# Packing the last key tile's three passes into two in a split-precision attention kernel

**Profile.** How to read it: one execution, slowest core, us unless ns; L and a number is a source line. 1 busy time by engine, 2 the same in 40 slices (tenths; PEclk the granted TensorE clock), 3 DMA queues, 4 the chain that set the end, 5 groups by cost and what they waited for, 6 DMA issues and landing times.

```text
span 945.1 us, 14703 instructions
## 1 busy us (share of the span) xinstructions
PE 918.7 (97%) x5605; PEld 842.0 (89%) x5605; DVE 629.7 (67%) x832; ACT 518.3 (55%) x595; POOL 417.8 (44%) x553
## 2 busy tenths in 40 slices
PE   6999999998999999999999999999999999999996
PEld 6999988877989999999999999999999999999986
DVE  5634241128677877786778677777778776868767
ACT  4333354447556656655675566466556646656551
POOL 0001011036444844594467356636654675448520
PEclk9999999999999999999999999999999999999998
DMA  8699997775989697979777978798878978895951
GB/s 299 240 376 364 352 363 255 255 211 143 285 209 254 149 264 186 250 158 261 201 229 166 273 201 219 192 274 175 229 208 220 200 232 233 187 228 123 224 92 59
DMA packets 176701, 213.59 MB, mean 226 GB/s; under 512 B 124248, under 2 KB 145286, under 8 KB 174584
## 3 DMA queue, kind: packets, MB, share of 16 engines
q1 hardware_dynamic: 161784, 184.02, 66.4%
q0 software_dynamic: 14848, 28.64, 16.2%
HBM read 110.70 MB, written 42.29 MB: 162 GB/s over the span
## 4 chain that ended last, share of the span: by engine, by line
PE 81%; DVE 8%; ACT 4%; issue 3%; DMA 3%; POOL 0%; SPq 0%; DVEq 0%; ACTq 0%
PE ps L1027 30%; PE ps L1004 28%; PE ps L970 13%; PE ps L984 6%; PE ps L1040 4%; DVE pt_lo L799 4%; DVE den L777 2%; DMA qraw<-q_spill 2%; ACT pt_hi L639 1%; ACT prob L621 1%; DMA land<-in_wk 1%; ACT o_hi L647 0%; PE ps L1089 0%; DVE z L911 0%; ACT eabs L623 0%
## 5 line engine op out<-in xcount | busy, mean ns | idle before, releaser
L1027 PE MATMUL ps<-pt_hi,v_hi 128*128 128x256 f32 (+3 forms) x880 | 255.4, 290 | 6.6 <-DVE pt_lo L799 6.6
L1027 PE MATMUL ps<-pt_hi,v_lo 128*128 128x256 f32 (+3 forms) x880 | 254.0, 289 | 0.0
L1027 PE MATMUL ps<-pt_lo,v_hi 128*128 128x256 f32 (+3 forms) x880 | 253.8, 288 | 0.0
L540 POOL DMA_DIRECT2D pt_lo<-turned x320 | 197.8, 626 | 85.5 <-PE ps L1027 54.8
L621 ACT ACTIVATE prob<-prob,nmin 128x1354 f32<-128x1354 f32 x88 | 125.8, 1429 | 189.2 <-DVE nmin L769 188.4
L1004 PE MATMUL ps<-k_hi,q_hi 128*128 128x512 f32 x528 | 195.0, 369 | 2.0 <-POOL q_lo L498 2.0
L1004 PE MATMUL ps<-k_lo,q_hi 128*128 128x512 f32 x528 | 195.0, 369 | 0.0
L1004 PE MATMUL ps<-k_hi,q_lo 128*128 128x512 f32 x528 | 193.9, 367 | 0.0
L495 POOL TENSOR_TENSOR q_hi<-qraw,zeros 128x256 fp32r<-128x256 f32 x88 | 71.2, 809 | 251.4 <-PE ps L1004 212.5
L1027 PEld LDWEIGHTS ps<-pt_hi,v_hi 128*128 128x128 f32 (+1 forms) x880 | 166.8, 190 | 10.0 <-issue 10.0
L1027 PEld LDWEIGHTS ps<-pt_lo,v_hi 128*128 128x128 f32 (+1 forms) x880 | 166.8, 190 | 0.0
(11 more groups left out here) (96 smaller groups left out, 1259.0 us busy)
## 6 DMA issues: line engine op xcount, KB each, us to landing
edge<-e_spill SPq DMA_DIRECT2D x85, 677.0 KB, 6.2
pt_lo<-turned SPq DMA_DIRECT2D x192, 88.0 KB, 4.9
pt_lo<-turned POOLq DMA_DIRECT2D x192, 88.0 KB, 4.4
kraw<-k_spill SPq DMA_DIRECT2D x8, 1354.0 KB, 8.2
qraw<-q_spill SPq DMA_DIRECT2D x8, 1354.0 KB, 12.1
v_spill<-v_out SPq DMA_DIRECT2D x40, 256.0 KB, 3.6
vraw<-v_spill SPq DMA_DIRECT2D x8, 1280.0 KB
e_spill<-edge SPq DMA_DIRECT2D x11, 677.0 KB, 9.3
```

The lines of the kernel that those rows point to most:

```text
L540: pool.dma_start(dst[SQ * q:SQ * q + SQ, 0:nb, a * WIDE[j]:a * WIDE[j] + w], src[SQ * a:SQ * a + SQ, q:BLOCKS:4, 0:w]).then_inc(moved_last ...
L1027: last = nc.tensor.matmul(o_ps[:, d, 0:c], v2[a][0:rows, k, d * P:(d + 1) * P], p, start=k == 0 and n == 0, stop=k == TILES - 1 and n == 2)
```

**Timings so far.**

- time, median of 3: 947.01 us
- the profiled execution: time, span: 946.91 us, 945.1 us
- TensorE busy: 918.7 us (97%)
- VectorE busy: 629.7 us (67%)
- ScalarE busy: 518.3 us (55%)
- GpSimd busy: 417.8 us (44%)
- granted TensorE clock, mean: 0.995 of full speed
- share of TensorE in the chain that ended last: 81%

**Reference program.**

```python
q = (x @ Wq).reshape(h, n, d)          # n = 1354, d = 256, h = 8
k = (x @ Wk).reshape(h, n, d)
v = (x @ Wv).reshape(h, n, d)
a = jnp.einsum('hnd,hmd->hnm', q, k) * d ** (-0.5)
a = a + adj + adj
a = jax.nn.softmax(jnp.where(adj == 0.0, -1000000.0, a), axis=-1)
a = jnp.where(adj == 0.0, 0.0, a)
out = jnp.einsum('hnm,hmd->hnd', a, v).transpose(1, 0, 2).reshape(n, h * d)
return _layernorm(x + out @ Wout, axis=-1)
```

**Change tried.** The probabilities' tile gets a second copy of its last 10 columns (`REST`), so that the last key tile has rows 74 to 83 equal to rows 64 to 73. For the last key tile, rows 96 to 127 of the high operand take the high weights of keys 0 to 31 of that tile, and those of the low operand the high weights of keys 32 to 63; the value operands get the low values in the rows that belong to them, so two passes give the sum of three. The copies are ScalarE instructions, and one small GpSimd DMA per head. The split of values and Wout moves from GpSimd to ScalarE (high) and VectorE (low). In the last group the second half of the product runs by output half, as do its split and projection; GpSimd instead of VectorE scales row tiles 0 to 7. In head 0 some loads, evacuations and splits change their order.

```diff
+REST = LAST - 2 * SQ
+    v_second = r.put("v_second", [P, D], F32R)
-        LOTS = ((0, 1), (8, 9), (10,), (2, 3), (4, 5), (6, 7))
+        LOTS = ((0, 1), (2, 3), (8, 9), (10,), (4, 5), (6, 7))
 # sync
-                    if t == (5 if h == 0 else 1):
+                    if t == (2 if h == 0 else 1):
                         sp.wait_ge(k_lo, 3 * (h + 1))
                         sp.dma_start(kraw[:, :, :], ...)
 # gpsimd
-                if t in (4, 5) and h > 0:
-                    split_v(h, t - 4)
                 if t == 5:
-                    split_wo(h)
+                    pool.wait_ge(v_copied, 3 * (h + 1))
+                    pool.dma_start(v2[0][LAST:LAST + REST, TILES - 1, :], v2[1][2 * SQ:LAST, TILES - 1, :]
+                                   ).then_inc(v_moved, 16)
...
+            for n, tiles in enumerate((range(4), range(4, LAST_TILES[0]))):
+                pool.wait_ge(rstd_done, n + 1)
+                for t in tiles:
+                    nc.gpsimd.tensor_scalar(z[:, t, :], z[:, t, :], mv[:, t, 0:1], rstd[:, t:t + 1],
+                                            ALU.subtract, ALU.mult).then_inc(z_normed, 1)
 # scalar: normalise(i)
+                nc.scalar.activation(prob[b][:, N:N + REST], prob[b][:, N - REST:N], ACT.Copy).then_inc(doubled, 1)
+            def pack(g):
+                c = COLS[g % GROUPS]
+                act.wait_ge(pt_lo, 2 * g + 2)
+                for n, p in enumerate((pt_hi_t, pt_lo_of(g))):
+                    nc.scalar.activation(p[3 * SQ:P, TILES - 1, 0:c], pt_hi_t[SQ * n:SQ * n + SQ, TILES - 1, 0:c],
+                                         ACT.Copy).then_inc(packed, 1)
+            def values_pack(h):
+                act.wait_ge(v_lo, 2 * h + 2)
+                last_hi, last_lo = (v[:, TILES - 1, :] for v in v2)
+                nc.scalar.activation(v_second[0:3 * SQ, :], last_hi[0:3 * SQ, :], ACT.Copy).then_inc(v_copied, 1)
+                nc.scalar.activation(v_second[3 * SQ:P, :], last_lo[SQ:2 * SQ, :], ACT.Copy).then_inc(v_copied, 1)
+                nc.scalar.activation(last_hi[3 * SQ:P, :], last_lo[0:SQ, :], ACT.Copy).then_inc(v_copied, 1)
+            def wout_high(h):
...
+                nc.scalar.activation(wo2[0][:, :, :], wo_raw[:, :, :], ACT.Copy).then_inc(wo_hi, 1)
 # scalar: for i in range(H * TILES)
+                if t == 5:
+                    values_pack(h)
+                if (t == 1 or t % 2 == 0 and t >= 4) and i > 5 and begun(i) >= 0:
+                    pack(begun(i))
...
                 normalise(i)
+                if t == (2 if h == 0 else 5):
+                    wout_high(h)
 # vector: for i in range(H * TILES)
+                if t in (3, 4) and h > 0:
+                    values_low(h, t - 3)
+                if t == 6 and h > 0:
+                    wout_low(h)
 # tensor
+            def passes(g, k):
+                (v_h, v_l), high, low = (v[:, k, :] for v in v2), pt_hi_t[:, k, :], pt_lo_of(g)[:, k, :]
+                if k == TILES - 1:
+                    return (v_h, high), (v_second, low)
+                return (v_h, high), (v_h, low), (v_l, high)
 # tensor: attend
+                    if k == TILES - 1:
+                        pe.wait_ge(packed, 2 * g + 2)
+                        pe.wait_ge(v_copied, 3 * h + 3)
+                        pe.wait_ge(v_moved, 16 * h + 16)
                     for d in range(DC):
-                        for n, (a, p) in enumerate(((0, high), (0, low), (1, high))):
+                        for n, (v, p) in enumerate(passes(g, k)):
...
+            def attend_last(g):
+                c, (k0, k1) = COLS[-1], HALVES[1]
+                pe.wait_ge(pt_lo, 2 * g + 2)
+                pe.wait_ge(end_lo, 3)
+                pe.wait_ge(packed, 2 * g + 2)
+                for d in range(DC):
+                    for k in range(k0, k1):
+                        for n, (v, p) in enumerate(passes(g, k)):
+                            last = nc.tensor.matmul(o_ps[:, d, 0:c], v[:, d * P:(d + 1) * P], p[:, 0:c],
+                                                    start=False, stop=k == k1 - 1 and n == 1)
+                    last.then_inc(half_done, 1)
...
-            attend(g, HALVES[1][0], TILES)
-            for b in range(3):
-                project_rows(b)
+            attend_last(g)
+            for d in range(DC):
+                for b in range(3):
+                    project_rows(b, d)
```

More of the change, by code:

```diff
@@ L232, in program @@
         summed, rden_ready, normed = sem("summed"), sem("rden_ready"), sem("normed")
-        blocked = sem("blocked")
+        blocked, doubled, packed = sem("blocked"), sem("doubled"), sem("packed")
+        v_copied, v_moved = sem("v_copied"), sem("v_moved")
         end_turned, end_hi, end_lo = sem("end_turned"), sem("end_hi"), sem("end_lo")
@@ L236, in program @@
         moved_last = [sem(f"moved_last{b}") for b in range(2)]
-        pt_hi, pt_lo, av_done = sem("pt_hi"), sem("pt_lo"), sem("av_done")
+        pt_hi, pt_lo, av_done, half_done = sem("pt_hi"), sem("pt_lo"), sem("av_done"), sem("half_done")
         o_hi, o_lo, y_done, y_added = sem("o_hi"), sem("o_lo"), sem("y_done"), sem("y_added")
@@ L240, in program @@
         stat_done, mean_done, std_done, rstd_done = sem("stat_done"), sem("mean_done"), sem("std_done"), sem("rstd_done")
-        z_normed, stored = sem("z_normed"), sem("stored")
+        z_normed, z_last, stored = sem("z_normed"), sem("z_last"), sem("stored")
         def groups():
@@ L299, in end_piece @@
             k0, k1, bank = ENDS[n]
-            rows = min(P, N - k0 * P)
+            rows = min(P, N + REST - k0 * P)
             got = ps[0:rows, bank * BANK:bank * BANK + (k1 - k0) * END_ROWS].rearrange("p (k a i) -> p k a i", a=3, i=SQ)
@@ L446, in _ @@
                 rows = min(P, N - t * P)
-                sp.wait_ge(z_normed, t + 1)
+                if t < LAST_TILES[0]:
+                    sp.wait_ge(z_normed, t + 1)
+                else:
+                    sp.wait_ge(z_last, t - LAST_TILES[0] + 1)
                 sp.dma_start(y[t * P:t * P + rows, :], z[0:rows, t, :]).then_inc(stored, 16)
@@ L498, in split_q @@
                 nc.gpsimd.tensor_tensor(lo, src, hi.bitcast(FP32), ALU.subtract).then_inc(q_ready, 1)
[L500 to L515, removed]
             split_q(0)
@@ L630, in normalise @@
                                      ).then_inc(normed, 1)
+                act.wait_ge(normed, i + 1)
+                if i >= 2:
+                    act.wait_ge(blocked, i - 1)
+                else:
+                    act.wait_ge(prob_clear, 2)
+                nc.scalar.activation(prob[b][:, N:N + REST], prob[b][:, N - REST:N], ACT.Copy).then_inc(doubled, 1)
[11 more added lines that the diff above has]
+                nc.scalar.activation(last_hi[3 * SQ:P, :], last_lo[0:SQ, :], ACT.Copy).then_inc(v_copied, 1)
             def high(g, half):
@@ L656, in values_high @@
                 nc.scalar.activation(v2[0][:, k0:k1, :], vraw[:, k0:k1, :], ACT.Copy).then_inc(v_hi, 1)
+            def wout_high(h):
+                act.wait_ge(wo_loaded, 16 * (h + 1))
+                if h == 0:
+                    spilled_all(act)
+                else:
+                    act.wait_ge(y_done, GROUPS * h)
+                nc.scalar.activation(wo2[0][:, :, :], wo_raw[:, :, :], ACT.Copy).then_inc(wo_hi, 1)
             for i in range(H * TILES):
@@ L672, in _ @@
                 if i == V_SOON:
+                    values_high(0, 0)
                     for n in behind[1:]:
@@ L675, in _ @@
                     behind = ()
-                    values_high(0, 0)
                     high(0, 0)
@@ L704, in _ @@
             high(g - 1, 1)
+            pack(g - 1)
             high(g, 0)
+            deviation(0, 4)
             end_high(0)
@@ L710, in _, with last_high @@
             end_high(2)
-            deviation(0, LAST_TILES[0])
-            product_high(g)
+            act.wait_ge(end_lo, 3)
+            pack(g)
+            def last_high(d):
+                act.wait_ge(half_done, d + 1)
+                act.wait_ge(y_done, g)
+                nc.scalar.activation(o2[0][:, d, 0:COLS[-1]], o_ps[:, d, 0:COLS[-1]], ACT.Copy).then_inc(o_hi, 1)
+            last_high(0)
+            deviation(4, LAST_TILES[0])
+            last_high(1)
             for t in LAST_TILES:
@@ L786, in turn_blocks @@
                 dst = turned[g % 2][:, 0:BLOCKS * WIDE[j]].rearrange("p (b w) -> p b w", w=WIDE[j])
-                dve.wait_ge(normed, i + 1)
+                dve.wait_ge(doubled, i + 1)
                 if g >= 2:
@@ L800, in low, with values_low, wout_low @@
                                         ).then_inc(pt_lo, 1)
-            def values_low(half):
+            def values_low(h, half):
                 k0, k1 = HALVES[half]
-                dve.wait_ge(v_hi, half + 1)
+                dve.wait_ge(v_hi, 2 * h + half + 1)
                 nc.vector.tensor_tensor(v2[1][:, k0:k1, :], vraw[:, k0:k1, :], v2[0][:, k0:k1, :].bitcast(FP32),
```

(83 more changed lines are left out.)

**Effect.** Run time went down by 1.2%.

The changed kernel takes 935.57 us (median of 5 runs, 933.49 to 937.85) against 947.1 for the kernel before: ratio 0.988, 95% interval 0.986 to 0.9899. It is 11.5 us faster; the prediction was 932 us, with a range of 928 to 938. The profiled execution took 936.86 us, its span is 935.0.

The account below looks back on a forecast made before the run. The prediction took TensorE to bound the kernel (918.7 us busy of a 945.1 us span). Its terms, 10.1 + 3 - 2 + 3 + 1 = 15 us, gave 932 us, 8 in 10 between 928 and 938.

Parts of the forecast that it names:

- dropped matmuls: Last key tile of each of 40 groups: two of six matmuls dropped, 10.1 us, nearly all on the path.
- the end: Before the last projection: its first half, finished by output half, fills TensorE's 1.77 us idle time; about 3 us gained.
- the start: Head 0: earlier loads and evacuations give perhaps 1 us.
- The 2 us lost: Where a group's third part already ends in a wait, 0.24 us saved only lengthens it; 2 us over eight heads.
- the way to end slower: ScalarE copies delay exponentials or TensorE at the last tile: 0.5 us in 40 groups, 20 us, about 952; slower 0.03.
- VectorE's stretched sum: Once per head, VectorE's one-column sum takes 3.27 us beside GpSimd's splits; without them about 0.4 us per head, 3 us.

**Why the direction and the range held, and the terms of the sum did not.**

The kernel went from 947.1 to 935.57 us; forecast were 932, in a range of 928 to 938. The sum was 10.1 us for dropped matmuls, less 2 for a wait, 3 for VectorE, 3 for the end and 1 for the start. The main cause of the measured gain is not the packing: with the packing undone and all else of the change kept the kernel took 938.33 us, 8.8 of the 11.5 us. The packing adds 2.8. The 8.8 us come from the splits moved off GpSimd together with an earlier load of head 1's keys (these alone took the kernel before from 947.76 to 940.06 us) and from the new end (alone 944.68 us). That the time fell in the range is in part luck: the term for the packing was 5 us too large, and those for the splits and the start, 4 us together, were nearly that much too small. A step is here the time from the first matmul of a row tile's scores to that of the next.

- **Dropped matmuls: 8 us net forecast (ten matmuls fewer per head, nearly all on the path), 2.8 measured. This step failed.** The dropped matmuls themselves came as forecast: against the kernel with the packing undone, four steps of a head are together 1.04 us shorter. But the step of row tile 7 is 0.54 us longer, 9.43 us against 8.89 (8.74 in the kernel before), 3.8 us in seven heads. VectorE makes Wout's low part last in its row tile 6, after a product split that waits for ScalarE, and the projection waits for it. About half of the 0.54 us is ScalarE's copies ahead of that split: with three passes and the copies kept the step was 9.17 us. The other half is TensorE, which comes 0.24 us earlier and waits that much longer. With that one subtraction a row tile earlier the step was 8.81 us, and the kernel took 932.69 us, 5.6 below the kernel without the packing, which keeps the subtraction in the later place. In head 0 TensorE also waited 1.1 us for the small DMA of the packing, which the forecast had put at nothing. The prediction asked whether ScalarE had idle time for the copies (it has, 63% busy after) and, as the way to end slower, whether they would hold up the exponentials or TensorE's last tile in each group (952 us; the kernel took 935.57). It did not ask what stands behind them in ScalarE's and VectorE's order, and it had counted the splits' move as a relief for VectorE and not as a new instruction ahead of the projection.

  By the medians the matmuls are worth 6.1 us (941.68 us with three passes and the copies kept) and the copies take 3.35 back (938.33 without them). In the profiled execution with the copies kept the wait for the small DMA was 2.2 us, though, with the granted clock at 0.50 for 3 us after it, so both figures may be too large.
- **The 2 us lost, because one group of a head ends in a wait that only grows: right.** The step of row tile 2 is 5.83 us before and after, although it has two matmuls fewer; the steps that the packing shortens are those of row tiles 4, 6, 8 and 10, by 0.24 to 0.32 us.
- **VectorE's stretched sum: the mechanism is right, its size was looked for in the wrong place.** Forecast were 3 us, 0.4 per head, for the sum that GpSimd's splits had stretched. It fell from 3.26 to 0.22 us, and row tile 6's step by 0.49 us per head beside the dropped matmuls; 0.15 of that went back at row tile 7. But the larger gain was in head 0, 3.4 us at its row tile 6, which the prediction had left out. TensorE's wait there for the groups' low weights fell from 2.11 to 0.18 us, since VectorE's subtraction took 1.74 us and not 2.85 beside GpSimd's splits. The other 1.5 us is the granted clock, 0.50 from 228.6 to 231.5 after that wait in the trace of the kernel before (0.21 us per matmul, not 0.12); with the new end alone the wait was as long (2.09 us), the clock stayed at 1.00 and the step was 10.28 us instead of 11.78, so not every execution has these 1.5 us to give. Moved alone, the splits changed nothing (946.96 us), since head 0 then waits 4.7 us for the load of head 1's queries and the granted clock is 0.50 for 4 us after it. Together with the keys' load three row tiles earlier, counted with other things as "perhaps 1 us", they brought the kernel before to 940.06 us, 7.7 us less than the 947.76 measured beside it. Of the 6.9 us between the splits alone and the splits with the earlier load, the traces account for 3.0, in head 0; the rest is open.
- **The end: 3 us forecast, 3.1 measured** (1.8 to 4.4) with the new end alone, 2.4 by its timeline. Forecast was that half of the last projection fills TensorE's idle time ahead of it and that its 18 matmuls then run at 0.12 us. Both came, and TensorE's part shrinks by more than 3 us: from the start of the last projection to its last matmul's start 2.07 us instead of about 3.6, and the 1.77 us of idle time is gone. The granted clock of the projection stays at 1.00, the level of 2.4 GHz (0.12 us per matmul), where after the pause it had been 0.50, 1.2 GHz, from 936.9 to 938.3 (0.21 us). Some is given back: VectorE's last three row tiles, which had run beside the slow matmuls, now stand behind the fast ones. From the start of the last projection matmul to the end of the last scaling it is 4.2 us in the changed kernel (927.17 to 931.41) where it was 2.9 (938.58 to 941.52).

These terms overlap and do not add up exactly: the move with the early load and the new end together would give 10.8 us, and the kernel with both gained 8.8; the intervals allow for it.

What had stretched VectorE's one-column sum can be seen in the kernel before. Timeline of GpSimd and VectorE there:

```profile
680.77 3.51 POOL L503 TENSOR_TENSOR v_lo<-vraw,v_hi 128x1536 fp32r<-128x1536 f32 x1
681.02 3.26 DVE L777 SCALAR_TENSOR_TENSOR den<-eabs,nabs,dsum 128x1 f32<-128x1 f32 x1 [0.32 <-ACT eabs L623]
...
687.25 1.30 POOL L514 TENSOR_TENSOR wo_lo<-wo_raw,wo_hi 128x512 fp32r<-128x512 f32 x1
...
687.27 1.62 DVE L769 CUSTOM_DVE_ANT_0 prob<-ps,edge,floor 128x1354 f32<-128x1354 f32 x1
```

The sum began at 681.02, just after GpSimd's split of the values had begun, and both ended at 684.28; its inputs all lie in SBUF. The bias, whose scores come from PSUM, took 1.62 us beside a GpSimd split; the mean of all 88 is 1.63. The Trainium skill, page "SBUF — State Buffer", section "Who interferes with whom", says that a VectorE instruction with two SBUF inputs contends with a GpSimd instruction that reads SBUF, and one with at most one, outside VectorE's 2-port modes, does not; both rows agree.

**What to carry to other kernels.**

When an engine that bounds a kernel gets shorter, look in the neighbours' order for the last instruction that each of its stages waits for; a moved instruction belongs where its input is ready (here 9 us earlier), not where the queue happens to have room. An idle share of 45% says that copies fit, not that nothing waits behind them. And time saved ahead of a stage that waits for a load is kept only if the load moves too.

**What the runs showed that was not expected.**

- Executions of one kernel differ by up to 4.4 us for the changed one (933.49 to 937.85) and by 7 us for the kernel before (943.55 to 950.60 in one series), and the traces show two places where it can happen. One is a head's end, where VectorE's split of the keys runs beside GpSimd's split of the queries, whose start depends on when their load lands. Timeline of VectorE in the kernel after, just ahead of heads 1, 3 and 4, three subtractions merged in a row:

```profile
263.17 4.46 DVE L801 TENSOR_TENSOR k_lo<-kraw,k_hi 128x1024 fp32r<-128x1024 f32 x3
...
445.50 3.11 DVE L801 TENSOR_TENSOR k_lo<-kraw,k_hi 128x1024 fp32r<-128x1024 f32 x3
...
535.86 3.66 DVE L801 TENSOR_TENSOR k_lo<-kraw,k_hi 128x1024 fp32r<-128x1024 f32 x3
```

  Ahead of head 4 a GpSimd split of the queries, alone 0.74 us, took 1.81, and the head's row tile 0 took 9.12 us instead of 8.03; head 1's took 10.01 us, where it was 8.12 in the kernel before.
- The other is TensorE's granted clock after a pause in head 0 or at its end. In the kernel before it fell after a wait of 2.11 us and stayed up after one of 2.02 us; in the kernel with the new end alone it stayed up after 2.09 us and fell after 1.74. The length of the pause alone does not tell which. The first matmul after the wait in row tile 6 of head 0, in the kernel before and with the new end alone, and the stretch from 230 to 232 us in each (length, busy time and count of PE, PEld, DVE, ACT and POOL, granted clock, DMA share, GB/s):

```profile
228.59 0.55 PE L1027 MATMUL ps<-pt_hi,v_hi 128*128 128x256 f32 x1 [2.11 <-DVE pt_lo L799]
230.00:232.00 2.00, 2.00 (x12) 2.00 (x11) 1.68 (x3) 1.96 (x4) 0.00 (x0) 0.53 0.13 51
...
228.03 0.35 PE L1048 MATMUL ps<-pt_hi,v_hi 128*128 128x256 f32 x1 [2.09 <-DVE pt_lo L816]
230.00:232.00 2.00, 2.00 (x19) 2.00 (x18) 1.35 (x3) 2.00 (x4) 0.00 (x0) 1.00 0.13 51
```

- A ScalarE copy of 32 partitions by 256 costs as much as one of 96 by 256, 0.42 us, and one of 10 columns 0.21 us; the 192 small copies of the packing (88 of 10 columns, 80 of the weights, 24 of the values) are 63 us of ScalarE's time.
- The issue of a DMA can itself be long: the small load of the last values took 4.96 us to issue while the keys' load was under way (2.53 in the kernel before), 0.56 us with the keys loaded earlier.
